# DLRM tower in FP32: where the transposes of the third block and later ones stand in TensorE's order

### What is the reference?

```python
e = jnp.stack([tbl_0[ids[:, 0]], ..., tbl_31[ids[:, 31]]], axis=1)   # 2048 x 32 x 64, float32
idx_i, idx_j = np.triu_indices(32, k=1)                              # 496 pairs
left = jnp.einsum('bpd,pde->bpe', e[:, idx_i, :], L0_rec_W)          # one 64x64 matrix for each pair
z = jnp.sum(left * e[:, idx_j, :], axis=-1)
h = jnp.concatenate([z, dense_ctx], axis=1)                          # 2048 x 512
h = jnp.maximum(h @ W_top1 + b_top1, 0.0)                            # 512 -> 512
h = jnp.maximum(h @ W_top2 + b_top2, 0.0)                            # 512 -> 256
y = h @ W_top3                                                       # 256 -> 1
```

### What does the change do?

In the third block and later ones, when the fifth product of a period is about to begin and no top-layer piece is put there, a `turn` that is allowed goes to that place (1), between products, and the one directly ahead of the sums (place 2) is left out in that period.

```diff
...
-        last, since = {}, -9
+        last, since, parted = {}, -9, False
...
             sum_up((t, i), CSLOTS)
             if since == 5 and crossed and todo and near // BURST > spread * (len(PIECES[t - 1]) - len(todo)):
                 make((t, i, 1))
+            elif since == 5 and t > 1 and may_turn():
+
+                turn((t, i, 1))
+                parted = True
             u = len(left_done)
...
             since = 0
             dve += waiting * reduce
             waiting = 0
-            if may_turn():
+            if not parted and may_turn():
                 turn((t, i, 2))
+            parted = False
             if b == 0:
                 sum_up((t, i), 0)
```

### What does the profiler show before the change?

How to read it: one execution, slowest core, us unless ns; L and a number is a source line. 1 busy time by engine, 2 the same in 40 slices (tenths; PEclk the granted TensorE clock), 3 DMA queues, 4 the chain that set the end, 5 groups by cost and what they waited for, 6 DMA issues and landing times.

```text
span 809.3 us, 16402 instructions
## 1 busy us (share of the span) xinstructions
PE 771.9 (95%) x4592; PEld 323.7 (40%) x4592; DVE 643.4 (79%) x765; ACT 621.7 (77%) x4756; POOL 483.5 (60%) x516
## 2 busy tenths in 40 slices
PE   2888879999999999999999999999999999999998
PEld 1455434434434333333334443343333443434333
DVE  1577577899987778999987878889978878898960
ACT  1556395898948769999867969789885869889782
POOL 6777777777777777777777777777377740000000
PEclk9999999999999999999999999999999999999999
DMA  4761211112122121111122121112022110001000
GB/s 132 232 228 34 47 47 28 47 28 48 27 55 53 27 53 28 29 41 41 28 53 54 28 53 27 28 35 49 10 54 53 27 43 2 1 2 29 0 2 1
DMA packets 27292, 36.46 MB, mean 45 GB/s; under 512 B 10592, under 2 KB 13840, under 8 KB 27072
## 3 DMA queue, kind: packets, MB, share of 16 engines
q0 software_dynamic: 16384, 16.81, 9.2%
q1 hardware_dynamic: 10528, 18.50, 7.7%
q10 hardware_dynamic: 288, 0.10, 0.1%
HBM read 26.97 MB, written 0.01 MB: 33 GB/s over the span
## 4 chain that ended last, share of the span: by engine, by line
PE 86%; DVE 6%; ACT 4%; issue 2%; POOL 1%; DMA 1%; DVEq 0%; POOLq 0%; ACTq 0%
PE left L519 29%; PE left L533 20%; PE z_sum L550 17%; PE side L574 6%; PE side L497 4%; ACT cprods L675 4%; DVE cprods L772 3%; PE side L578 3%; PE left L510 2%; PE left L574 2%; DVE prods L763 2%; PE left L578 1%; PE left L520 1%; POOL kept L462 1%; DMA raw<-in_tbl,idx 1%
## 5 line engine op out<-in xcount | busy, mean ns | idle before, releaser
L675 ACT ACTIVATE cprods<-cprods 128x64 f32<-128x64 f32 x2304 | 551.7, 245 | 30.2 <-DVE cprods L772 30.1
L462 POOL DMA_INDIRECT raw<-in_tbl,idx x384 | 362.4, 944 | 132.5 <-issue 114.7
L675 ACT ACTIVATION_READ_ACCUMULATOR cprods<-cprods 128x1 f32 x2304 | 440.3, 191 | 0.0
L763 DVE TENSOR_TENSOR prods<-left,x 128x1024 f32<-128x1024 f32 (+2 forms) x360 | 351.9, 1004 | 79.1 <-PE left L520 70.6
L519 PE MATMUL left<-x,w 64*128 64x512 f32 (+2 forms) x720 | 307.8, 529 | 7.5 <-DVE cprods L772 6.6
L520 PE MATMUL left<-x,w 64*128 64x512 f32 (+2 forms) x720 | 308.1, 530 | 0.0
L772 DVE TENSOR_TENSOR cprods<-left,kept 128x1024 f32<-128x1024 f32 x192 | 233.6, 1218 | 55.2 <-PE left L534 50.7
L533 PE MATMUL left<-w,x 64*128 64x512 f32 x384 | 205.8, 619 | 5.9 <-DVE cprods L772 4.1
L534 PE MATMUL left<-w,x 64*128 64x512 f32 x384 | 206.4, 620 | 0.0
L519 PEld LDWEIGHTS left<-x,w 64*128 64x128 f32 x720 | 118.6, 189 | 162.8 <-issue 88.6
L550 PE MATMUL z_sum<-prods,sel 128*32 128x512 f32 (+2 forms) x1520 | 150.8, 515 | 0.0
(11 more groups left out here) (36 smaller groups left out, 250.0 us busy)
## 6 DMA issues: line engine op xcount, KB each, us to landing
raw<-in_tbl,idx POOLq DMA_INDIRECT x384
mixed<-x SPq DMA_DIRECT2D x48, 128.0 KB
kept<-in_tbl,idx POOLq DMA_INDIRECT x128, 2.4
w<-in_w_pairs SPq DMA_DIRECT2D x2, 896.0 KB
mixed<-x SPq DMA_DIRECT2D x16, 96.0 KB
w<-in_w_pairs SPq DMA_DIRECT2D x2, 640.0 KB, 3.8
w<-in_w_pairs SPq DMA_DIRECT2D x1, 1024.0 KB, 7.1
w<-in_w_top SPq DMA_DIRECT2D x1, 1024.0 KB
```

The costliest lines, as they stand in the source:

```text
L462: pool.indirect_dma_start(rows, None, tables[2 * n + h], bass.IndirectOffsetOnAxis(ap=idx[:, i:i + 1], axis=0),).then_inc(landed, 16)
L675: last = nc.scalar.activation(one, one, ACT.Copy, accum_out=cz[:, c:c + 1])
L763: nc.vector.tensor_tensor(prods_both(q, wide), left_both(u, wide), by, ALU.mult).then_inc(prods_ready, 1)
```

### How long did it take before?

| | |
|---|---|
| time, median of 3 runs | 811.43 us (811.0 to 812.24) |
| the profiled execution | 811.13 us, its span 809.3 us |
| TensorE matmul busy | 771.9 us, 95% of the span |
| VectorE busy | 643.4 us, 79% |
| ScalarE busy | 621.7 us, 77% |
| GpSimd busy | 483.5 us, 60% |
| chain that ended last | PE 86%, DVE 6%, ACT 4% |
| granted clock of TensorE | 1.00 from 100 us to the end |
| the third block (t = 2) | about 234 to 418 us |
| 300 to 340 us, busy | PE 39.99, DVE 36.06, ACT 37.82 us |
| 235 to 262 us, busy | PE 26.60, DVE 20.52, ACT 16.07 us |
| start to start of two product pairs with no wait | 0.43 us; a product is two of them |
| the sums at 318.23 us, start to the next product | 1.86 us, and 0.10 us each for the switch before and after |
| the period from 317.65 to 327.10 us | 7 products, 3 of them crossing, no top-layer run |
| one crossing product's sums on ScalarE | 12 x 245 ns |

### What was expected?

Periods without a top-layer run were to fall from 9.45 us to about 9.0, near VectorE's 8.97; nine such periods give 4 us, and with small gains and costs about 3.5 us off: 808.0 us, between 805.8 and 811.3.

### What happened to the run time?

The edit saved 0.51% of the run time.

| | before | after |
|---|---|---|
| time, median | 811.20 us (six runs, 810.87 to 812.24) | 806.92 us (six runs, 806.20 to 808.22) |
| ratio of after to before | | 0.9949, 95% interval 0.9937 to 0.9961 |
| span of the profiled execution | 809.3 us | 805.3 us |

What follows compares the result with a forecast made beforehand.

Steps and rivals of the forecast that it cites:

- these periods have slack: Third-block periods without a top-layer run: 9.45 us against TensorE's 8.64 and VectorE's 8.97; the stretch leaves VectorE idle about 0.45.
- the price of two switches: Transposes moved after the fourth product: two switches of about 0.1 us, so 0.79 us a run instead of 0.58.
- VectorE's total, 8.97 us: Seven-product periods without a top-layer run: seven multiplies at 1.13 us plus 1.06 for reductions; period falls from 9.45 to about 9.0.
- periods of six products as TensorE's, at 8.0 us either way: Periods with six products: TensorE sets 8.0 us with either order, so each gains only 0 to 0.2 us.
- the number of moved runs: About seven seven-product periods in the third block and two in the fourth give 4 us; a few TensorE-limited ones cost 0.2 each.
- ScalarE's load: ScalarE, at 37.8 of 40 us, may keep back part of the gain; three crossing sums and a copy are about 9.3 us.
- The rival: ScalarE holds these periods, VectorE's idle time stays, about 15 moved runs cost 0.2 us each: 814.5 us; chance of slower 0.10.

### Why was the prediction right, and where a step of it missed?

**The cause.** The kernel became 4.3 us faster (811.20 to 806.92, ratio 0.9949) since twelve runs of four transposes, 0.58 us each, left a loop that set the pace of their periods. TensorE may be at most three products ahead of VectorE. After its last product of a period it makes none during the transposes and the sums; the loop runs through four of VectorE's multiplies (4.54 us), TensorE's seventh product (1.20 with the start), the transposes (0.58), the sums (1.86) and the next first product (1.25): 9.43 us, and the periods took 9.41 to 9.45. Without the transposes it is 8.85, and TensorE's own work is then just as long, 8.86 with the extra switches between its tile shapes; five periods took 8.86 to 8.87. Four runs show the cause. With the transposes directly behind the sums, still in the loop, a period stayed at 9.42 us. With VectorE's multiplies of crossing products cut to an eighth of the columns and ScalarE's sums of them from 12 segments to 8, which takes VectorE's load off the loop, the period fell from 9.44 to 8.65 us with the transposes left where they were. In a run with the same work left out and the transposes moved, that period took 8.85 us and most moved runs cost 0.20 us each. With only VectorE's reductions cut and the transposes left where they were, the kernel took 810.73 us beside 810.69.

**Right: these periods have slack that neither engine's total explains, and the back-to-back stretch makes it.** The prediction read that from 9.45 us against 8.64 of TensorE's own work, and placed 0.45 us of VectorE's idle time behind the sums, as the stretch outlasts what three bank pairs hold. Behind the sums that end the first six of these periods VectorE idled 0.41 to 0.78 us before the change; after it, behind the same sums, not at all four times, and 0.49 and 0.19 us twice.

**Right: the price of two switches.** It put an isolated run at 0.79 us in place of 0.58. With VectorE's multiplies shortened, so that TensorE was the limit, a moved run cost 0.19 to 0.21 us in seven of the twelve periods. In the Trainium skill, TensorEngine Tiling (Array Packing), Key Properties, says that changing the tiling mode drains the engine; the trace agrees, with 0.10 us where 64-row products give way to 128-row transposes and 0.10 where they come back.

**Wrong: that VectorE's total, 8.97 us, was what these periods fall to.** It counted seven multiplies and 1.06 us of reductions. The reductions hold up the next multiply by 0.97 us, so the total is 8.90, close to the 8.86 of TensorE's own work, but it sets no pace. Before the change, cutting the reductions to 0.31 us left the kernel at 810.73 us beside 810.69, and VectorE only idled longer, 1.18 us in place of 0.43. With the transposes moved and the reductions cut, five of the periods still took 8.85 to 8.86 us and the kernel 806.61. With the order of before the reductions run while VectorE has no product, so they are off the loop. The step made the gain per period too small, 0.45 us, where half of the seven-product periods gave 0.58.

**Wrong: periods of six products as TensorE's, at 8.0 us either way.** They were in the same loop, with three multiplies in place of four, which gives 8.30: they took 8.27 and 8.28 us before and 7.99 after.

**Mis-sized: the number of moved runs.** About seven in the third block and two in the fourth were taken to gain, and some to lose. Twelve moved, ten of them in seven-product periods, and every one gained, 0.24 to 0.59 us each, 5.38 in all.

**Missed: 1.4 us given back on ScalarE.** The prediction feared ScalarE's load (37.8 of 40 us). The load was no obstacle, but its order was: the schedule's model put one crossing product's sums behind a copy that waits for TensorE's sums, ScalarE idled 2.52 us, and TensorE later waited 1.40 us for the side bank, the one bank that transposes and top-layer results share. With the changed order and ScalarE's sums where they were before, the kernel took 805.82 us, and the period 10.79 in place of 12.23. The gain that was too small (3.5 us forecast, 5.38 in the moved periods) and this loss that was not seen partly cancel. That 808.0 came within 1.1 us of 806.92 is in part luck.

**The rival** that ScalarE holds these periods, and the moved runs are paid in full at 814.5 us, did not come: they fell by up to 0.59 us with ScalarE's work unchanged.

In the Trainium skill, Perfetto Trace Analysis, Identifying Performance Opportunities (Optimization Strategy), says that the same gap repeating on an engine that should be full can mean too little PSUM or SBUF for the next tile. The trace agrees as far as it goes: VectorE's gap of 0.4 us came back in period after period, and TensorE's next products waited for one of three bank pairs. No run here had a fourth pair.

### What carries over to other kernels?

When two engines hand work through a few buffers and neither is full, write down the loop through the buffers, from start to start in the trace, before adding up either engine's total: while the loop is the limit only what lies in it is worth removing, and work that falls into the other engine's gap is free. Work that uses none of those buffers belongs between the hand-overs and not next to the other long stretch without one, but only where the loop is the limit, since the extra mode switches cost about 0.2 us a time here. When a schedule is made by a model, look at what else the change moved in it: here one reordered sum took back a quarter of the gain.

### What did the runs show of the hardware that was not expected?

Waits of 0.14 to 0.17 us for a bank did not show as idle time of TensorE. Before the change, product pairs in a loop-bound period stood 0.57 to 0.60 us apart in place of 0.43, and the profile named no wait; the busy time was 3.5 us larger. Three reductions took 1.06 us with 256 columns each and 0.31 with 16. The 0.75 us between them is for 240 of the 256 columns, so by an estimate from these two about 0.80 of the 1.06 us goes by the elements and a quarter does not.
